# Second attention layer: output projection in float32, the sub-norm weight moved to the output copies

### What does this kernel compute?

```python
p = p1 - lam * p2                                  # two softmax maps per pair of heads, 8 pairs
o = jnp.einsum('bhqk,bkhe->bqhe', p, v)            # 256 values per pair of heads
rms = jax.lax.rsqrt(jnp.mean(o * o, axis=-1, keepdims=True) + EPS)
o = o * rms * subln_w                              # subln_w: 256 weights, the same for each pair
o = o * (1.0 - LAMBDA_INIT)
o = o.reshape(B, S, H * D)                         # 16 heads x 128
return o @ out_w.T + out_b                         # 2048 x 256
```

### Which lines change?

The output projection of the second attention takes the output and the weights in float32, with one matmul in place of three. The weights are used as the DMA brings them, in two buffers by the parity of the group, with a semaphore for each. The scale by the sub-norm weight moves to the copies of the transposed output, two of 2x128 columns in place of one of 512. The high and low halves of the weights and the low half of the output are gone, and so are their calls on ScalarE and VectorE. The DMAs of the weights of groups 0 and 1 are issued with those groups' other weights.

```diff
-        rawo1 = sb("a1", "rawo1", [P, 4, D], F32)
+        wo1 = sb("a1", "wo1", [P, 2, 4, D], F32)
...
-        wo1h = sb("a1", "wo1h", [P, 2, 4, D], F32R)
-        wo1l = sb("a1", "wo1l", [P, 2, 4, D], F32R)
...
-        oTh1 = sb("y", "oTh1", [P, 2, D], F32R)
-        oTl1 = sb("y", "oTl1", [P, 2, D], F32R)
+        oT1 = sb("y", "oT1", [P, 2, D], F32)
...
             def out_w1(g):
-                if g:
-                    sp.wait_ge(a1.wol, g)
-                sp.dma_start(rawo1[:], ins["w1o"][g]).then_inc(s_rawo1, 16)
+                if g >= 2:
+                    sp.wait_ge(a1.proj_out, 2 * (g - 1))
+                sp.dma_start(wo1[:, g % 2], ins["w1o"][g]).then_inc(s_wo1[g % 2], 16)
...
-                if g in (0, 2):
-                    out_w1(g // 2)
+                if g < 2:
+                    out_w1(g)
             for g in range(2, NG):
                 out_w1(g)
...
             def oproj1(m):
                 g, h = divmod(m, 2)
-                pe.wait_ge(a1.otl, m + 1)
-                pe.wait_ge(a1.wol, g + 1)
+                pe.wait_ge(a1.oscaled, m + 1)
+                pe.wait_ge(s_wo1[g % 2], 16 * (g // 2 + 1))
                 for u in range(2):
                     for c in range(2):
-                        w = bass.ts(c, P)
-                        last = three(ps[:, out_bank1(m), bass.ts(u, D)], oTh1[:, u, w], oTl1[:, u, w],
-                                     wo1h[:, g % 2, 2 * h + c], wo1l[:, g % 2, 2 * h + c], c == 0, c == 1)
+                        last = mm(ps[:, out_bank1(m), bass.ts(u, D)], oT1[:, u, bass.ts(c, P)], wo1[:, g % 2, 2 * h + c], c == 0, c == 1)
                 last.then_inc(a1.proj_out, 1)
...
-            def wo_high1(g, c):
-                act.wait_ge(s_rawo1, 16 * g + 16)
-                if g >= 2:
-                    act.wait_ge(a1.proj_out, 2 * (g - 1))
-                nc.scalar.activation(wo1h[:, g % 2, c], rawo1[:, c], ACT.Copy, scale=subs[:, c % 2:c % 2 + 1]).then_inc(a1.woh, 1)
...
-            def o_high1(m):
+            def o_scaled1(m):
+
                 act.wait_ge(a1.ot, m + 1)
                 if m:
                     act.wait_ge(a1.proj_out, m)
-                nc.scalar.activation(oTh1[:].rearrange("p u n -> p (u n)"), ps[:, out_bank1(m), :], ACT.Copy).then_inc(a1.oth, 1)
+                o = ps[:, out_bank1(m), :].rearrange("p (u c n) -> p u c n", u=2, c=2)
+                for c in range(2):
+                    last = nc.scalar.activation(oT1[:, :, bass.ts(c, P)], o[:, :, c], ACT.Copy, scale=subs[:, c:c + 1])
+                last.then_inc(a1.oscaled, 1)
...
-            def wo_low1(g, c):
-                dve.wait_ge(a1.woh, 4 * g + c + 1)
-                last = nc.vector.scalar_tensor_tensor(wo1l[:, g % 2, c], rawo1[:, c], subs[:, c % 2:c % 2 + 1], r(wo1h[:, g % 2, c]),
-                                                      ALU.mult, ALU.subtract)
-                if c == 3:
-                    last.then_inc(a1.wol, 1)
...
-            def o_low1(m):
-                dve.wait_ge(a1.oth, m + 1)
-                nc.vector.tensor_tensor(oTl1[:].rearrange("p u n -> p (u n)"), ps[:, out_bank1(m), :], r(oTh1[:].rearrange("p u n -> p (u n)")),
-                                        ALU.subtract).then_inc(a1.otl, 1)
```

More of the change, by code:

```diff
@@ L80 @@
 COLBLOCKS_AT1 = (-7, -6, -5, -5)
-WO_AT1 = (1, 1, 1, 3)
 PIECES = 3 * NG
@@ L377, in build @@
         s_lraw, s_first, s_const, s_y, s_small1 = (sem(n) for n in ("lora_w_loaded", "first_constants_loaded", "constants_loaded", "y_loaded", "layer1_small_loaded"))
-        s_raw0, s_rawvo0, s_rawpe0, s_rawo1, s_ff1raw, s_out = (
-            sem(n) for n in ("head_qk_w0_loaded", "head_vo_w0_loaded", "rope_w0_loaded", "out_w1_loaded", "ffn_w1_loaded", "out_stored"))
+        s_raw0, s_rawvo0, s_rawpe0, s_ff1raw, s_out = (
+            sem(n) for n in ("head_qk_w0_loaded", "head_vo_w0_loaded", "rope_w0_loaded", "ffn_w1_loaded", "out_stored"))
+        s_wo1 = [sem(f"out_w1_of_{n}_groups_loaded") for n in ("even", "odd")]
         s_ff0raw = [sem(f"ffn_w0_{m}_loaded") for m in range(3)]
@@ L425, in __init__ @@
                     a.wkvl = sem("a1_w_of_keys_values_low_done")
-                    a.woh = sem("a1_wo_high_done")
-                    a.wol = sem("a1_wo_low_done")
+                    a.oscaled = sem("a1_o_transposed_scaled")
                     a.bias = sem("a1_biases_scaled")
@@ L1520, in _ @@
                 if pair_due(n, 6) is not None:
-                    o_high1(pair_due(n, 6))
+                    o_scaled1(pair_due(n, 6))
                 for s in parts_at1(n - 1, True):
@@ L1529, in _ @@
                         columns_high1(later1(n, COLBLOCKS_AT1[k]), k)
-                    if later1(n, WO_AT1[k], 0) is not None:
-                        wo_high1(later1(n, WO_AT1[k], 0), k)
                 if piece_at1(n + 1) is not None:
@@ L1545, in _ @@
             o_squares1(PAIRS1 - 3)
-            wo_high1(NG - 1, 3)
             ffn_magnitudes1(PIECES - 1)
@@ L1549, in _ @@
             exp1(UNITS1 - 1)
-            o_high1(PAIRS1 - 3)
+            o_scaled1(PAIRS1 - 3)
             probs_high1(UNITS1 - 2)
@@ L1554, in _ @@
             o_squares1(PAIRS1 - 2)
-            o_high1(PAIRS1 - 2)
+            o_scaled1(PAIRS1 - 2)
             o_copy1(PAIRS1 - 1)
             o_squares1(PAIRS1 - 1)
-            o_high1(PAIRS1 - 1)
+            o_scaled1(PAIRS1 - 1)
             normalize(act, f1, PRE, 0)
@@ L1911, in _ @@
                     part_low1(s)
[L1912 to L1915, removed]
+                for k in (1, 2):
+                    if later1(n - 1, COLBLOCKS_AT1[k]) is not None:
                         columns_low1(later1(n - 1, COLBLOCKS_AT1[k]), k)
-                    if later1(n - 1, WO_AT1[k], 0) is not None:
-                        wo_low1(later1(n - 1, WO_AT1[k], 0), k)
                 if 0 <= n < UNITS1:
@@ L1936, in _ @@
             combined1(UNITS1 - 1)
-            o_low1(PAIRS1 - 3)
             ffn_weights1(PIECES - 1)
@@ L1941, in _ @@
             y_added1(PAIRS1 - 3)
-            wo_low1(NG - 1, 3)
-            o_low1(PAIRS1 - 2)
             ffn_kept1(dve, nc.vector, PIECES - 1)
-            o_low1(PAIRS1 - 1)
             y_added1(PAIRS1 - 2)
```

### What does the profiler show before the change?

How to read it: one execution, slowest core, us unless ns; L and a number is a source line. 1 busy time by engine, 2 the same in 40 slices (tenths; PEclk the granted TensorE clock), 3 DMA queues, 4 the chain that set the end, 5 groups by cost and what they waited for, 6 DMA issues and landing times.

```text
span 380.0 us, 6282 instructions; the slowest of 8 cores (374.7 to 380.0 us)
## 1 busy us (share of the span) xinstructions
PE 293.7 (77%) x2254; PEld 252.0 (66%) x2254; DVE 280.1 (74%) x453; ACT 209.4 (55%) x490; POOL 200.5 (53%) x202
## 2 busy tenths in 40 slices
PE   1695848896967696996888777777979988687593
PEld 1673636784966595995677675656868887566482
DVE  2379365677869979687678877769799999986282
ACT  3254319954736473763566573726766849564360
POOL 0203932790547365994147285827658839574141
PEclk9989669996989898999999985969899999999695
DMA  6736895400110000004542002000400001000000
GB/s 193 208 110 152 232 307 150 118 2 0 29 29 1 13 19 0 2 2 145 219 138 84 29 0 83 29 1 7 161 0 23 34 2 57 2 1 0 2 0 28
DMA packets 13758, 24.79 MB, mean 65 GB/s; under 512 B 1952, under 2 KB 8992, under 8 KB 13600
## 3 DMA queue, kind: packets, MB, share of 16 engines
q1 hardware_dynamic: 13728, 24.40, 21.1%
HBM read 22.04 MB, written 0.26 MB: 59 GB/s over the span
## 4 chain that ended last, share of the span: by engine, by line
PE 45%; DVE 31%; issue 11%; ACT 6%; POOL 4%; DMA 1%; SPq 0%; POOLq 0%; ACTq 0%; DVEq 0%
PE ps L927 39%; DVE wo1l L1769 4%; PE ps L1026 3%; DVE p L1848 2%; DVE ql L1866 2%; DVE fs L1896 2%; DVE pTl L1873 1%; DMA xraw<-in_xT 1%; ACT E L1339 1%; DVE wqf L1584 1%; DVE w1l L1764 1%; DVE negm L1833 1%; DVE ql L1702 1%; PE ps L1050 1%; DVE wqf L1583 1%
## 5 line engine op out<-in xcount | busy, mean ns | idle before, releaser
L1339 ACT ACTIVATE E<-ps,negm 128x512 f32<-128x512 f32 (+3 forms) x64 | 33.2, 531 | 14.3 <-DVE negm L1651 14.3
L843 POOL TENSOR_TENSOR ql<-qf,qh 128x1024 fp32r<-128x1024 f32 x6 | 14.3, 2388 | 50.5 <-ACT qh L1358 50.5
L1651 DVE TENSOR_REDUCE negm<-ps 128x2 f32<-128x1024 f32 (+3 forms) x32 | 26.2, 818 | 17.7 <-PE ps L927 17.6
L927 PE MATMUL ps<-kTh,qh 128*128 128x256 f32 (+2 forms) x64 | 24.5, 382 | 15.5 <-DVE ql L1702 10.7
L1366 ACT ACTIVATE pTh<-ps 128x1024 f16<-128x1024 f32 (+3 forms) x32 | 22.6, 706 | 24.3 <-PE ps L1026 22.6
L1657 DVE TENSOR_TENSOR pTl<-ps,pTh 128x1024 f16<-128x1024 f32 (+3 forms) x32 | 26.2, 819 | 11.7 <-ACT pTh L1366 11.5
L833 POOL TENSOR_TENSOR swp<-swp,sinq 64x1024 f32<-64x1024 f32 x7 | 16.9, 2410 | 18.5 <-DMA swp<-qf 18.1
L1457 ACT ACTIVATE E<-ps,negm 128x256 f32<-128x256 f32 (+1 forms) x32 | 18.3, 579 | 14.9 <-DVE negm L1833 14.9
L1026 PE MATMUL ps<-ident,E 128*128 128x128 f32 x160 | 24.3, 287 | 2.1 <-ACT E L1339 1.6
L927 PEld LDWEIGHTS ps<-kTh,qh 128*128 128x128 f32 x64 | 12.6, 197 | 17.4 <-issue 12.6
L722 POOL TENSOR_TENSOR fm<-fm,fs 128x512 bf16<-128x512 bf16 x10 | 11.6, 1161 | 23.6 <-DVE fm L1898 23.6
(11 more groups left out here) (274 smaller groups left out, 1205.6 us busy)
## 6 DMA issues: line engine op xcount, KB each, us to landing
raw<-in_w1qkv SPq DMA_DIRECT2D x16, 256.0 KB, 3.7
wraw<-in_ffn SPq DMA_DIRECT2D x3, 1024.0 KB, 11.6
wraw<-in_ffn SPq DMA_DIRECT2D x1, 3072.0 KB, 12.5
rawqn<-in_w0qn SPq DMA_DIRECT2D x4, 512.0 KB, 4.3
rawo<-in_w0o SPq DMA_DIRECT2D x4, 512.0 KB, 7.0
swp<-qf SPq DMA_DIRECT2D x16, 128.0 KB, 2.3
rawo<-in_w1o SPq DMA_DIRECT2D x4, 512.0 KB, 3.6
rawpe<-in_w0pe SPq DMA_DIRECT2D x4, 256.0 KB, 5.7
```

Source lines behind the costliest of these rows:

```text
L843: nc.gpsimd.tensor_tensor(ql0[:, at[0], at[1]], q_, r(qh0[:, at[0], at[1]]), ALU.subtract).then_inc(a0.projlo, 1)
L927: return nc.tensor.matmul(o, l, rr, start=start, stop=stop)
L1339: last = nc.scalar.activation(E0[:, n % 2, j, 0:kw(i)], o[:, 0:kw(i)], ACT.Exp, bias=negm[:, n % 4, j:j + 1], accum_out=lsum[:, n % 8, j:j ...
L1651: nc.vector.tensor_reduce(negm[:, n % 4, :], o[:, :, 0:kw(unit0(n)[1])], axis=AX.X, op=ALU.max, negate=True).then_inc(a0.negmax, 1)
```

### What were the times without the change?

| What | Value |
|---|---|
| Device time, median of 3 | 384.97 us |
| Span of the profiled execution, slowest core | 380.0 us |
| Spans of the eight cores | 374.7 to 380.0 us |
| TensorE matmul busy | 293.7 us (77%) |
| VectorE busy | 280.1 us (74%) |
| ScalarE busy | 209.4 us (55%) |
| GpSimd busy | 200.5 us (53%) |
| Chain that ended last: TensorE, VectorE, issue | 45%, 31%, 11% |

### Faster or slower?

Change in run time: -4.1%.

The changed kernel takes 367.84 us (median of 5 runs) against 384.41 us for the kernel before on the same chip (median of 5, with two runs more than the 384.97 us above): ratio 0.9594, 95% interval 0.9496 to 0.9693, so 16.6 us less.

A forecast was written before the change was run, and what follows sets the result against it. The prediction took VectorE to set the pace in the second attention layer: at most 17.4 us on the path, less 7 us for TensorE and the round trip, about 10.5 us off 385, so 374.5 us, range 367.5 to 381.5.

The forecast's parts named there:

- VectorE sets the pace, and 14.3 us of the weights' instructions lie on the chain: Second attention layer, 244 to 352 us: removed low halves of the output weights hold 13.2% of the chain, 14.3 us.
- The low halves of the output bring a share of the 3.1 us that they held of the chain: 244 to 352 us: eight removed VectorE instructions of 0.68 us each hold 2.9% of the chain, 3.1 us.
- the forecast gave the last pair about 0.7 us: End of the layer: the last pairs keep nearly the whole saving, about 0.7 us each.
- ScalarE's 8 us give little: 16 high halves of 0.5 us each leave ScalarE, 8 us of an engine about 60% busy, so little gain.
- The float32 product costs TensorE about as much as three float32r ones: Output projection: 32 float32 matmuls, 20 us in records, replace 96 of 27 us; TensorE's load about level, perhaps 2 us up.
- the 0.63 us: Median record of a float32 matmul with 256 columns, against 0.28 us for the present ones.
- The rival in which float32 eats the gain: Float32 matmuls block TensorE 0.63 us each, adding about 9 us; end near 386 us. Within 1% had chance 0.09.
- A deduction of 7 us: Taken off the saving because TensorE, full in 295 to 305 us, or the round trip limits about half the groups.
- the sum: The forecast's total: 17.4 - 7 = about 10.5 us off 385 us.
- the full 17.4 us that stood on the chain: 244 to 352 us: upper bound of the saving, 14.3 us of weights plus 3.1 us of output low halves.

### Why was the prediction right in its cause and short in its size?

The main cause is that 16 VectorE instructions, which made the low halves of the output weights, stood on the path that sets the end, and the change removes them. With them alone put back into the changed kernel, where nothing reads what they write, it took 382.28 us, 1.0001 times the kernel before; with them alone taken out of the kernel before, three products and all, it took 366.13 us, a ratio of 0.9566 against 0.9594 for the whole change.

**VectorE sets the pace, and 14.3 us of the weights' instructions lie on the chain: right.** VectorE was busy 9.8 to 9.9 of 10 us in the middle of the layer. The measured gain of the whole change is 16.6 us, and of this part alone 17 us; it is more than the 14.3 us, and the clock, below, is a part of why. These instructions took 0.47 us with GpSimd idle and up to 1.50 us beside its products, so much of their time on the chain goes with what ran next to them, though no run took that away.

**The low halves of the output bring a share of the 3.1 us that they held of the chain: not borne out.** The kernel that kept them, with only the weights off VectorE, was as fast as the fully changed one, and its stretch from the first to the last transposes of outputs (66.4 to 66.9 us) is no longer than the changed kernel's 66.8 to 66.9. Either they had slack in front of them once the weights were gone, or the float32 product and the split copies cost what they gave; no run parts the two. At the end of the layer, where the forecast gave the last pair about 0.7 us, that pair's copies and products came out 0.2 us shorter.

**ScalarE's 8 us give little: about right.** With its copies of the weights put back into the changed kernel, and nothing reading them, it took 370.31 us against 367.84.

**The float32 product costs TensorE about as much as three float32r ones: right.** The eight float32 instructions of one pair of heads took 1.54 us, the twelve before 1.4 us. The reading behind it was off: the 0.63 us came from records of other, earlier products, and a product shows not as one record of 0.63 us but as two of 0.38, of which 64 make 24 us against 27 before, not 20. The rival in which float32 eats the gain, at 386 us, didn't occur, as a product holds TensorE for 0.385 us and not for 0.63.

**A deduction of 7 us, since TensorE becomes the limit in half of the groups, as does the round trip between the engines: mis-sized, and its reason only half true.** This is the term by which 374.5 us was 6.7 us too slow; the measured time lies only 0.3 us inside the fast end of the range, 367.5 us. Something of that kind exists: between the first and the last transposes of outputs 11.5 us of removed instructions lay on the chain and 7.7 us came back, so 3.8 us were lost. But TensorE's load is not what took them: with an estimated 4.2 us of matmuls taken off it there, the stretch shortened by only 1.1 us. What the chain shows is the round trip from VectorE's sums and `p` to TensorE's transposes and scores and back, 12.1 us for two units in the changed kernel and 11.6 to 11.8 us with TensorE lightened.

**Missing from the sum: the clock that the VectorE pauses cost TensorE.** In the kernel before, TensorE waited 4.3 us behind three of the weight instructions, and its clock fell to half, 1.2 in place of 2.4 GHz; between 245 and 255 us all eight cores had 0.66 to 0.83 granted, and 20 matmuls took 5.96 us. After the change the clock there is 0.93 to 1.00. That this costs time, and isn't only a sign of idleness, shows in the kernel before with 28 useless matmuls in its pauses: the same 20 matmuls took 3.30 us behind the same pause, and the stretch from the start of the layer to the first output transposes went from 56.7 to 52.5 us on seven of eight cores. The change shortens that stretch to 48.8 to 50.2 us, by 6.2 to 8.0 us, where 5.2 us of weight instructions lay on its chain. At the end another 1.4 us come from the clock in the feed-forward block, 64 matmuls in 8.70 us against 9.49 and 32 in 3.98 against 4.63. What moved the clock there is not shown: with the 16 instructions alone taken out, the end of the kernel was as long as before (32.5 to 32.8 us on seven cores, against 31.0 after the full change). The clock gave back most of what was lost in the middle, so the gain came out near the full 17.4 us that stood on the chain. That is luck: two effects nearly cancel, and the deduction had neither right.

The Trainium skill, TensorE: Matmul & The Clock Gate, HAM oscillation — how this bites in real kernels, describes a matmul kernel whose waits on transfers throttle the clock again and again, so that each burst of matmuls starts cold. This case's traces agree, with a wait on VectorE in the place of the transfer: 0.66 to 0.83 granted behind the pause, 1.00 on seven cores with the pause filled.

### What carries over to other kernels?

On an engine that is busy 98% of a stretch, look for preparation of constants first: weights that can be used as they arrive cost it nothing, and one float32 product costs TensorE about what three float32r ones do (1.54 us against 1.4 us for four products of 256 columns). Time on the chain of an engine that another engine waits for is worth more than its length where the wait also lowers TensorE's clock, so read the granted clock of the windows behind each long wait and price it by the same group of matmuls at either clock. It is worth less where a second loop is close behind; take chain shares as an upper bound for each loop, and test the next limit by lightening it.

### What did the runs show of the hardware that wasn't expected?

- Useless matmuls made a kernel slightly faster. 28 of them in two pauses shortened the layer's first part by 4.2 us on seven cores and the device time by 0.5%, 2 us (ratio 0.9946, 0.9915 to 0.9977).
- The clock's fall differs between cores that run the same program: with this filler there was one core of eight on which the clock was 0.68 in 235 to 245 us and 0.83 in 245 to 255 us, and no gain there.
- A VectorE instruction on two SBUF tiles took 0.47 us at its shortest and 1.37 us at the median, with the same shape. In the kernel before, one of the 16 on core 0 ran with nothing on GpSimd and took 0.47 us, and one beside two short GpSimd instructions (0.2 and 0.3 us) took 0.48. The 14 beside a GpSimd product of 1.2 to 1.5 us took 0.78 to 1.50 us, and every one of them ended 0.28 us after such a product did; the other seven cores show the same. At 0.47 us each the 16 would hold VectorE for 7.5 us; they held it for about 18. The Trainium skill, SBUF — State Buffer, SBUF: two separate sides, says that an instruction of VectorE with two SBUF inputs and one of GpSimd that reads SBUF lock a port pair against each other for the whole instruction. The lengths agree with that, and no run here took GpSimd's work away to show it, nor what that alone would have gained. The one that ran alone:

```profile
L1769 DVE SCALAR_TENSOR_TENSOR wo1l<-rawo,subs,wo1h x1: 471/471/471, 305.4 to 305.4; 128x256 fp32r<-128x256 f32 x1
```
